# One gathered tile of 128 edges in every 64 is fetched row by row by SP

## The chip, the cores and the metric

The kernel runs on one core of a Trainium2 chip. Time is device microseconds (us) of one execution. The runs of the kernel before took 4148.73, 4151.08 and 4151.92 us; the median is 4151.08.

## What is computed

The reference is one layer of a graph network with a residual. There are 12500 nodes with 32 features and 412500 edges, sorted by their target node.

```python
h = jnp.maximum(_layernorm(x, axis=-1), 0.0)        # 12500 x 32
x_j, x_i = h[src], h[dst]                           # one row per edge
msg = jnp.concatenate([x_i, x_j - x_i], axis=-1)
m = relu(relu(relu(msg @ W1 + b1) @ W2 + b2) @ W3 + b3) @ W4 + b4   # 64, 128, 64, 32 wide
s = segment_sum(m, dst);  cnt = segment_sum(1, dst)
x = x + s / max(cnt, 1)
```

## The kernel before

**Stage one, the tables.** The first layer's product is taken per node and not per edge: `A_tab` holds x_i's part (three bf16 pieces per row that add up to fp32), `B_tab` x_j's part (12500 rows of 64 fp32, 256 bytes each). An edge then needs the sum of one row of each. Both tables are in DRAM.

**Stage two, the groups.** 412500 edges are 3223 tiles of 128 (`P`), and T = 4 tiles make one group of 512 edges; there are G = 806 groups. As the edges are sorted by target, a group touches at most W = 32 neighbouring target nodes. So SP loads one window of 32 rows of `A_tab` for a group (`A_w`, L595 and L596: it loads the window's first node from `base_row` into a register and starts a DMA of 96 rows of 128 bytes from that address). The sources are anywhere, so GpSimd fetches the rows of `B_tab` with one indirect DMA of 128 rows for each tile (`gather`, L143 to L150) into `B_g`.

`B_g`, `A_w` and `idx` have U = 16 buffers, one per group, used in a ring. Step g of an engine uses buffer u = g modulo 16. SP may load `A_w` of group g when PE has finished the first-layer product of group g - 16 (`z1_ready`, L594). GpSimd may gather group g when ScalarE has written the row numbers of that group (`idx_ready`, L145), which it does right after the ReLU of group g - 16 (L677, then L136).

**PE's step** (L602 on) works on several groups at once, each a layer further on: L610 the last layer of group g - 4, L615 and L617 the third layer of g - 2, L624 the sum over edges of g - 3, L631 the second layer of g - 1, then the first layer of g: L637 multiplies the one-hot matrix `OT` with the window `A_w` after a wait for `a_in[u]`, and L640 adds the four tiles of `B_g`, transposed by a product with the identity, after a wait for `b_in[u]`. L648 transposes the one-hot matrix of the next group. VectorE makes the one-hot matrices (L698, L703) and adds the result (L693), ScalarE does the ReLUs (L662, L672, L677).

**The loops.** `groups` (L578 to L586) writes the steps of the first 16 groups out one after another, then runs a rolled loop of 48 turns with 16 steps each (groups 16 to 783), then writes out the last 22. Here a "turn" is one pass of that loop: 16 groups, 64 tiles. In the rolled steps g is a value in a register; `isinstance(g, int)` is true only in the written-out ones. Each engine runs its own copy of the loop, in the order of the code, and waits on semaphores for the others.

The waits on `b_in[u]` count 16 for each gather that has landed. The whole sequence of stage two is under the branch of a flag; another branch does the same slowly for edges that are not sorted densely enough and doesn't run here.

Of the kernel before, what the change touches and what calls it, by code (L numbers as in the profile page):

```python
# [21 lines left out]
def build(nc, x, src, dst, W1, b1, W2, b2, W3, b3, W4, b4, out):  # L22
    fp32, bf16, i32 = mybir.dt.float32, mybir.dt.bfloat16, mybir.dt.int32
# [3 lines left out]
    P = 128  # L27
    N, D = x.shape
# [17 lines left out]
    T = 4  # L46
    GE = T * P
# [6 lines left out]
    U = 16  # L54
    GP = U - 1
    GL = (G - U) // U
# [4 lines left out]
    NT = -(-E // P)  # L61
# [3 lines left out]
    def dram(name, shape, dt):  # L65
        return nc.dram_tensor(name, shape, dt, kind="Internal").ap()

    A_tab = dram("A_tab", (N * 3, H1), bf16)
    B_tab = dram("B_tab", (N, H1), fp32)
# [4 lines left out]
    with ctx:  # L74
        def sb(name, shape, dt=fp32):
            return ctx.enter_context(nc.sbuf_tensor(name, shape, dt))

        def sem(name):
            return ctx.enter_context(nc.semaphore(name))
# [27 lines left out]
        eps_c = sb("eps_c", [P, 1])  # L107
        flag_i = sb("flag_i", [1, 1], i32)
        idx = sb("idx", [P, U, T], i32)
        B_g = sb("B_g", [P, U, T, H1])  # L110


# [19 lines left out]
        b_in = [sem(f"b_in{u}") for u in range(U)]  # L132
# [3 lines left out]
            nc.scalar.activation(idx[:, u, :], src_T[:, bass.ds(g, 1), :].rearrange("p g j -> p (g j)"),  # L136
                                 ACT.Copy).then_inc(idx_ready, 1)

        def tiles(g):

            return min(T, NT - g * T) if isinstance(g, int) else T

        def gather(pool, g, u):  # L143

            pool.wait_ge(idx_ready, g + 1)  # L145
            pool.sem_inc(turn, 1)
            for j in range(tiles(g)):
                nc.gpsimd.indirect_dma_start(  # L148
                    out=B_g[:, u, j, :], out_offset=None, in_=B_tab[:, :],
                    in_offset=bass.IndirectOffsetOnAxis(ap=idx[:, u, j:j + 1], axis=0)).then_inc(b_in[u], 16)  # L150
# [391 lines left out]
        def unless_zero(eng, s, count):  # L542

            if not isinstance(count, int) or count > 0:
                eng.wait_ge(s, count)

        with nc.If(flag == 0):
            fast = ExitStack()
            with fast:
# [3 lines left out]
                def fsem(name):  # L553
                    return fast.enter_context(nc.semaphore(name))
# [11 lines left out]
                y = bank[7][0:DX, 0:W]  # L566

                a_in = [fsem(f"a_in{u}") for u in range(U)]
                ones_set = fsem("ones_set")
                o_ready, ot_ready, otc_ready = fsem("o_ready"), fsem("ot_ready"), fsem("otc_ready")  # L570
                z1_ready, behind_dstready, z3_ready, seg_ready = fsem("z1_ready"), fsem("behind_dstready"), fsem("z3_ready"), fsem("seg_ready")
# [3 lines left out]
                def live(g):  # L575
                    return not isinstance(g, int) or 0 <= g < G

                def groups(eng, step, first=0, after=0):  # L578

                    for g in range(first, U):  # L580
                        step(g, g % U)
                    with eng.Fori(1, GL) as i:
                        for u in range(U):
                            step(i * U + u, u)
                    for g in range(GL * U, G + after):
                        step(g, g % U)  # L586
# [3 lines left out]
                @fblock.sync  # L590
                def _(sp):
                    def step(g, u):

                        unless_zero(sp, z1_ready, g - U + 1)  # L594
                        first = sp.value_load(base_row[0:1, bass.ds(g, 1)], min_val=0, max_val=N - W)  # L595
                        sp.dma_start(A_w[:, u, :], A_tab[bass.ds(first * 3, KA), :]).then_inc(a_in[u], 16)  # L596
                    sp.wait_ge(A_out, 16 * KC)
                    groups(sp, step)

                @fblock.gpsimd  # L600
                def _(pool):
                    groups(pool, lambda g, u: gather(pool, g, u), first=GP)  # L602

                @fblock.tensor
                def _(pe):
                    def step(g, u):
                        if live(g - 4):
                            pe.wait_ge(segc_ready, g - 3)
                            unless_zero(pe, acc_done, g - 4)
                            nc.tensor.matmul(y, w4[:], seg_sb[:], start=True, stop=True).then_inc(y_ready, 1)  # L610
                        if live(g - 2):
                            b = (u - 2) % 2
                            pe.wait_ge(h2_ready, g - 1)
                            unless_zero(pe, h3_ready, g - 3)
                            nc.tensor.matmul(z3[b][:, 0:T * H3], ones_b[:], b_k[:, 0:1, :].to_broadcast([3, T, H3]), start=True, stop=False)  # L615
                            for j in range(T):
                                last = nc.tensor.matmul(z3[b][:, j * H3:(j + 1) * H3], h2[:, b, j * P:(j + 1) * P], w3[:],  # L617
                                                        start=False, stop=(j == T - 1))
                            last.then_inc(z3_ready, 1)
                        if live(g - 3):  # L620
                            s, b = (u - 3) % U, (u - 3) % 2
                            pe.wait_ge(h3_ready, g - 2)
                            for j in range(T):
                                last = nc.tensor.matmul(seg[b], h3[:, b, j, :], O[:, s, j, :, 0],  # L624
                                                        start=(j == 0), stop=(j == T - 1))
                            last.then_inc(seg_ready, 1)
                        if live(g - 1):
                            b = (u - 1) % 2
                            pe.wait_ge(h1_ready, g)
                            unless_zero(pe, h2_ready, g - 2)  # L630
                            nc.tensor.matmul(z2[b][:, :], w2[:], h1[:, b, :], start=True, stop=True).then_inc(behind_dstready, 1)  # L631
                        if live(g):
                            b = u % 2
                            pe.wait_ge(otc_ready, g + 1)
                            pe.wait_ge(a_in[u], (g - u) * (16 // U) + 16)
                            unless_zero(pe, h1_ready, g - 1)
                            nc.tensor.matmul(z1[b][0:H1, :], A_w[:, u, :], OT[:, b, :], start=True, stop=False)  # L637
                            pe.wait_ge(b_in[u], (g - u) * (16 * T // U) + 16 * tiles(g))
                            for j in range(T):
                                last = nc.tensor.matmul(z1[b][0:H1, j * P:(j + 1) * P], B_g[:, u, j, :], ident[:],  # L640
                                                        start=False, stop=(j == T - 1))
                            last.then_inc(z1_ready, 1)
                        if live(g + 1):
                            s = (u + 1) % U
                            pe.wait_ge(o_ready, g + 2)
                            unless_zero(pe, otc_ready, g + 1)
                            for j in range(T):
                                last = nc.tensor.transpose(ot_ps[0:KA, j * P:(j + 1) * P],  # L648
                                                           O[:, s, j, :, :].rearrange("p w k -> p (w k)"), ident[:])
                            last.then_inc(ot_ready, 1)  # L650
                    groups(pe, step, first=-1, after=4)

                @fblock.scalar
# [53 lines left out]
        with nc.Else():  # L707
            gen = ExitStack()
            with gen:
# [3 lines left out]
                def gsem(name):  # L713
                    return gen.enter_context(nc.semaphore(name))
# [25 lines left out]
                low_set, tab_zero, ids_in, clip_ready, rows_in, g_chain = (  # L740
                    gsem("low_set"), gsem("tab_zero"), gsem("ids_in"), gsem("clip_ready"), gsem("rows_in"), gsem("g_chain"))
# [220 lines left out]
```

## Time and profile before

| | |
|---|---|
| median of three runs | 4151.08 us |
| profiled execution, its own time | 4148.98 us |
| its span | 4147.2 us |
| PE busy, matmuls | 4034.7 us, 97% |
| GpSimd busy | 3079.1 us, 74% |
| ScalarE busy | 1632.2 us, 39% |
| VectorE busy | 1174.1 us, 28% |
| granted TensorE clock, mean | 0.970 |

A busy share is that of the whole span. SP has no busy time in the table, as all of its instructions count as issuing. PE's matmuls overlap with the loads of their weights, and a PE that is shown as busy isn't at its peak. In the rows, PEld is the weight load of PE, and a q behind an engine's name (SPq) is its sequencer. "Issue" is idle time for which the profile shows no releaser.

### The profile page before, as it was taken

To read this page: it belongs to the slowest core of one execution; us is meant where nothing else is said; L and a number is where in the kernel's file an instruction comes from. 1 tells how busy PE (TensorE), PEld (TensorE's weight loads), DVE (VectorE), ACT (ScalarE), POOL (GpSimd) and SP (SyncE) were. 2 spreads that over 40 slices of the span, in tenths; PEclk is the share of its full clock that TensorE was granted. 3 is DMA by queue.
4 is the path that set the end of the run, shared out by engine and by line. 5 is a ranking of instruction groups with operands and counts; after the bars stand their busy time and mean duration, and the time that the engine had idled before them with its cause. 6 is when DMAs were issued, how large, how long until landed. Compare 5 with 4: busy or idle time off the path is not lost. (4 is left out here: it accounts for less than half of the span.)

```text
span 4147.2 us, 91152 instructions
## 1 busy us (share of the span) xinstructions
PE 4034.7 (97%) x27708; PEld 2768.7 (67%) x27708; DVE 1174.1 (28%) x2541; ACT 1632.2 (39%) x4099; POOL 3079.1 (74%) x3251
## 2 busy tenths in 40 slices
PE   6899999999999999999999999999999999999998
PEld 4577777776666666666666666666666666666666
DVE  4222222222222222222222222222222222222222
ACT  3344444444333333333333333333333333333334
POOL 4777777777777777777777777777777777777774
PEclk7899999999999999999999999999999999999998
DMA  4211111111111111111111111111111111111111
GB/s 139 49 29 29 29 29 29 29 29 29 29 29 29 29 29 29 29 29 29 29 29 29 29 29 29 29 28 29 29 28 29 29 29 28 29 29 29 29 29 31
DMA packets 199388, 132.90 MB, mean 32 GB/s; under 512 B 143066, under 2 KB 145455, under 8 KB 198902
## 3 DMA queue, kind: packets, MB, share of 16 engines
q0 software_dynamic: 103136, 105.82, 13.5%
q1 hardware_dynamic: 96122, 26.65, 2.9%
q8 instruction: 17, 0.28, 0.0%
q14 instruction: 17, 0.14, 0.0%
q10 hardware_dynamic: 96, 0.02, 0.0%
HBM read 120.97 MB, written 9.60 MB: 31 GB/s over the span
## 5 line engine op out<-in xcount | busy, mean ns | idle before, releaser
L148 POOL DMA_INDIRECT B_g<-B_tab,idx x3223 | 3058.5, 949 | 1014.5 <-issue 978.4
L703 DVE CAST OT<-bank 96x512 bf16<-96x512 f32 x806 | 553.6, 687 | 2617.0 <-PE bank L648 2617.0
L640 PE MATMUL bank<-ident,B_g 128*64 128x128 f32 x6448 | 890.6, 282 | 39.3 <-DMA B_g<-B_tab,idx 16.8
L631 PE MATMUL bank<-h,w 64*128 64x512 f32 x1612 | 906.5, 642 | 0.0
L617 PE MATMUL bank<-w,h 128*128 128x64 f32 x6448 | 891.8, 281 | 0.0
L640 PEld LDWEIGHTS bank<-ident,B_g 128*64 128x64 f32 x6448 | 733.0, 140 | 202.9 <-DMA B_g<-B_tab,idx 175.9
L617 PEld LDWEIGHTS bank<-w,h 128*128 128x128 f32 x6448 | 781.1, 191 | 99.3 <-issue 6.3
L672 ACT ACTIVATE h<-bank,b2c 128x512 f32<-128x512 f32 x806 | 554.2, 688 | 695.3 <-PE bank L631 695.3
L662 ACT ACTIVATE h<-bank 128x256 f32<-128x256 f32 x806 | 309.6, 384 | 1082.6 <-PE bank L617 1080.9
L677 ACT ACTIVATE h<-bank 64x512 f32<-64x512 f32 x806 | 476.6, 591 | 619.2 <-PE bank L640 618.7
L648 PE MATMUL bank<-ident,O 128*96 128x128 f32 x3224 | 533.0, 289 | 24.5 <-DVE O L698 24.5
L624 PE MATMUL bank<-O,h 128*65 128x32 f32 x6448 | 495.6, 224 | 0.0
L637 PEld LDWEIGHTS bank<-OT,A_w 96*64 96x64 bf16 x806 | 85.5, 106 | 613.0 <-issue 611.8
L698 DVE TENSOR_TENSOR O<-rel_T,iota_w 128x384 f32<-128x384 f32 x806 | 451.4, 560 | 0.0
L624 PEld LDWEIGHTS bank<-O,h 128*65 128x65 f32 x6448 | 446.7, 139 | 0.1
L648 PEld LDWEIGHTS bank<-ident,O 128*96 128x96 f32 x3224 | 323.0, 129 | 168.8 <-issue 143.5
L637 PE MATMUL bank<-OT,A_w 96*64 96x512 bf16 x806 | 325.5, 404 | 0.8 <-DVE OT L703 0.8
L631 PEld LDWEIGHTS bank<-h,w 64*128 64x128 f32 x1612 | 237.6, 185 | 36.2 <-ACT h L677 0.4
L615 PE MATMUL bank<-b_k,ones_b 3*128 3x256 bf16 x806 | 226.8, 281 | 0.6 <-ACT h L672 0.6
L693 DVE TENSOR_TENSOR big<-bank,big 33x32 f32 x806 | 147.7, 183 | 260.2 <-issue 249.4
L610 PEld LDWEIGHTS bank<-seg_sb,w 65*33 65x33 f32 x1612 | 114.0, 110 | 153.9 <-issue 152.3
L610 PE MATMUL bank<-seg_sb,w 65*33 65x32 f32 x1612 | 204.1, 209 | 0.6 <-ACT seg_sb L667 0.6
(75 smaller groups left out, 686.5 us busy)
## 6 DMA issues: line engine op xcount, KB each, us to landing
B_g<-B_tab,idx POOLq DMA_INDIRECT x3223
A_w<-A_tab SPq DMA_DIRECT2D x806, 12.0 KB
A_tab<-A_p SPq DMA_DIRECT2D x2, 1125.0 KB
big<-zeros SPq DMA_DIRECT2D x5, 322.3 KB
out_dram<-o_sb SPq DMA_DIRECT2D x10, 156.2 KB
big<-in_src SPq DMA_DIRECT2D x1, 1536.0 KB
big<-in_dst SPq DMA_DIRECT2D x1, 1536.0 KB
B_tab<-B_sb SPq DMA_DIRECT2D x2, 750.0 KB
```

Of the source, the lines that this page charges most:

```text
L148: nc.gpsimd.indirect_dma_start(out=B_g[:, u, j, :], out_offset=None, in_=B_tab[:, :], in_offset=bass.IndirectOffsetOnAxis(ap=idx[:, u, j:j ...
L610: nc.tensor.matmul(y, w4[:], seg_sb[:], start=True, stop=True).then_inc(y_ready, 1)
L617: last = nc.tensor.matmul(z3[b][:, j * H3:(j + 1) * H3], h2[:, b, j * P:(j + 1) * P], w3[:], start=False, stop=(j == T - 1))
L624: last = nc.tensor.matmul(seg[b], h3[:, b, j, :], O[:, s, j, :, 0], start=(j == 0), stop=(j == T - 1))
L631: nc.tensor.matmul(z2[b][:, :], w2[:], h1[:, b, :], start=True, stop=True).then_inc(behind_dstready, 1)
L637: nc.tensor.matmul(z1[b][0:H1, :], A_w[:, u, :], OT[:, b, :], start=True, stop=False)
L640: last = nc.tensor.matmul(z1[b][0:H1, j * P:(j + 1) * P], B_g[:, u, j, :], ident[:], start=False, stop=(j == T - 1))
L648: last = nc.tensor.transpose(ot_ps[0:KA, j * P:(j + 1) * P], O[:, s, j, :, :].rearrange("p w k -> p (w k)"), ident[:])
L672: nc.scalar.activation(h2[:, b, :], z2[b][:, :], ACT.Relu, bias=b2c[:]).then_inc(h2_ready, 1)
L677: nc.scalar.activation(h1[:, b, :], z1[b][0:H1, :], ACT.Relu).then_inc(h1_ready, 1)
L698: nc.vector.tensor_tensor(O[:, s, :, :, :].rearrange("p j w k -> p j (w k)"), rel_T[:, bass.ds(g + 1, 1), :].rearrange("p g j -> p (g j)") ...
L703: nc.vector.tensor_copy(OT[:, b, :], ot_ps[0:KA, :]).then_inc(otc_ready, 1)
```

## The change

In each rolled turn, the last tile (`T - 1`) of the turn's first group (`u == 0`) isn't gathered by GpSimd. SP fetches its 128 rows of `B_tab` one by one:

- At step u = 14 SP starts a DMA of 128 source numbers from `src` in DRAM into `row_ids` in SBUF, for the group two steps later.
- At steps u = 0 to 12 SP loads ten row numbers (eight at the last) from `row_ids` into registers, and starts a DMA of 256 bytes for each, from the loaded address into one partition of `B_g`. It does so behind its load of `A_w` for the same step, and waits for the numbers at u = 0.
- PE waits at u = 0 for these rows on four semaphores, beside the gathers of the group's other three tiles. The count of gathers in buffer 0 is one lower for each rolled turn (`tiles`, `landed`).

The first 16 and the last 22 groups are as before.

```diff
@@ -107,6 +107,8 @@
         eps_c = sb("eps_c", [P, 1])
         flag_i = sb("flag_i", [1, 1], i32)
         idx = sb("idx", [P, U, T], i32)
+        row_ids = sb("row_ids", [1, P], i32)
+        RB = 10
         B_g = sb("B_g", [P, U, T, H1])
 
 
@@ -136,15 +138,24 @@
             nc.scalar.activation(idx[:, u, :], src_T[:, bass.ds(g, 1), :].rearrange("p g j -> p (g j)"),
                                  ACT.Copy).then_inc(idx_ready, 1)
 
-        def tiles(g):
-
-            return min(T, NT - g * T) if isinstance(g, int) else T
+        def tiles(g, u):
+
+            if isinstance(g, int):
+                return min(T, NT - g * T)
+            return T - 1 if u == 0 else T
+
+        def landed(g, u):
+
+            if not isinstance(g, int):
+                return (g - u) * (16 * tiles(g, u) // U) + 16 * T
+            turns = range(u, g + 1, U)
+            return 16 * sum(T - 1 if u == 0 and 1 <= n < GL else tiles(t, u) for n, t in enumerate(turns))
 
         def gather(pool, g, u):
 
             pool.wait_ge(idx_ready, g + 1)
             pool.sem_inc(turn, 1)
-            for j in range(tiles(g)):
+            for j in range(tiles(g, u)):
                 nc.gpsimd.indirect_dma_start(
                     out=B_g[:, u, j, :], out_offset=None, in_=B_tab[:, :],
                     in_offset=bass.IndirectOffsetOnAxis(ap=idx[:, u, j:j + 1], axis=0)).then_inc(b_in[u], 16)
@@ -566,6 +577,8 @@
                 y = bank[7][0:DX, 0:W]
 
                 a_in = [fsem(f"a_in{u}") for u in range(U)]
+                ids_in, row_turn = fsem("row_ids_in"), fsem("row_turn")
+                row_in = [fsem(f"row_in{k}") for k in range(4)]
                 ones_set = fsem("ones_set")
                 o_ready, ot_ready, otc_ready = fsem("o_ready"), fsem("ot_ready"), fsem("otc_ready")
                 z1_ready, behind_dstready, z3_ready, seg_ready = fsem("z1_ready"), fsem("behind_dstready"), fsem("z3_ready"), fsem("seg_ready")
@@ -594,8 +607,21 @@
                         unless_zero(sp, z1_ready, g - U + 1)
                         first = sp.value_load(base_row[0:1, bass.ds(g, 1)], min_val=0, max_val=N - W)
                         sp.dma_start(A_w[:, u, :], A_tab[bass.ds(first * 3, KA), :]).then_inc(a_in[u], 16)
+                        if not isinstance(g, int) and u * RB < P:
+                            if u == 0:
+                                sp.wait_ge(ids_in, g * (16 // U))
+                                sp.sem_inc(row_turn, 1)
+                            rows = range(u * RB, min(u * RB + RB, P))
+                            ids_of = nc.values_load_multi_w_load_instructions(
+                                row_ids[0:1, rows[0]:rows[-1] + 1], engines=[mybir.EngineType.SP],
+                                min_val=0, max_val=N - 1, skip_runtime_bounds_check_because="node numbers are below N")[1]
+                            for p, n in zip(rows, ids_of):
+                                sp.dma_start(B_g[p:p + 1, 0, T - 1, :], B_tab[bass.ds(n, 1), :]).then_inc(row_in[p % 4], 16)
+                        if u == U - 2 and (not isinstance(g, int) or g < U):
+                            sp.dma_start(row_ids[:], src[bass.ds((g + 2) * GE + (T - 1) * P, P)].rearrange("(o e) -> o e", o=1)).then_inc(ids_in, 16)
                     sp.wait_ge(A_out, 16 * KC)
                     groups(sp, step)
+                    sp.wait_ge(ids_in, 16 * GL)
 
                 @fblock.gpsimd
                 def _(pool):
@@ -635,7 +661,10 @@
                             pe.wait_ge(a_in[u], (g - u) * (16 // U) + 16)
                             unless_zero(pe, h1_ready, g - 1)
                             nc.tensor.matmul(z1[b][0:H1, :], A_w[:, u, :], OT[:, b, :], start=True, stop=False)
-                            pe.wait_ge(b_in[u], (g - u) * (16 * T // U) + 16 * tiles(g))
+                            pe.wait_ge(b_in[u], landed(g, u))
+                            if not isinstance(g, int) and u == 0:
+                                for k in range(4):
+                                    pe.wait_ge(row_in[k], g * (P * 4 // U))
                             for j in range(T):
                                 last = nc.tensor.matmul(z1[b][0:H1, j * P:(j + 1) * P], B_g[:, u, j, :], ident[:],
                                                         start=False, stop=(j == T - 1))
```

## Rows read from the trace of the kernel before

**Rows 1.** The page: span, busy time of each engine, DMA queues.

```profile
span 4147.2 us, 91152 instructions
PE 4034.7 (97%) x27708; PEld 2768.7 (67%) x27708; DVE 1174.1 (28%) x2541; ACT 1632.2 (39%) x4099; POOL 3079.1 (74%) x3251
...
q0 software_dynamic: 103136, 105.82, 13.5%
q1 hardware_dynamic: 96122, 26.65, 2.9%
q8 instruction: 17, 0.28, 0.0%
```

**Rows 2.** The stretches view: columns in its first line, one early and one late stretch.

```profile
core 0: us, PE busy (x) PEld busy (x) DVE busy (x) ACT busy (x) POOL busy (x), PEclk, DMA share, GB/s
500.00:1000.00 500.00, 499.67 (x3604) 351.22 (x3604) 147.50 (x318) 206.59 (x531) 378.56 (x399) 1.00 0.16 29
2500.00:3000.00 500.00, 493.45 (x3400) 335.71 (x3399) 138.23 (x300) 194.90 (x500) 378.14 (x400) 0.98 0.16 29
```

**Rows 3.** Line L637 in three stretches: count, ns min/median/max, first and last start.

```profile
L637 PE MATMUL bank<-OT,A_w x32: 403/403/403, 201.5 to 347.5; 96*64 96x512 bf16 x32
...
L637 PE MATMUL bank<-OT,A_w x400: 403/403/634, 1993.5 to 3992.0; 96*64 96x512 bf16 x134
...
L637 PE MATMUL bank<-OT,A_w x38: 403/403/403, 3917.0 to 4103.7; 96*64 96x512 bf16 x38
```

**Rows 4.** The waits, 1200 to 3900 us: who for whom, total us, times, longest.

```profile
PEld bank L640 <- DMA B_g<-B_tab,idx: 149.5, 404, 0.8
```

**Rows 5.** The groups by line: count, busy us, mean ns, idle before and its cause.

```profile
L148 POOL DMA_INDIRECT B_g<-B_tab,idx x3223 | 3058.5, 949 | 1014.5 <-issue 978.4 <-DMA B_tab<-B_sb 32.1 <-ACT idx L136 3.7
...
L640 PE MATMUL bank<-ident,B_g 128*64 128x128 f32 x6448 | 890.6, 282 | 39.3 <-DMA B_g<-B_tab,idx 16.8
```

**Rows 6.** Line L148 over the whole span, columns as in rows 3.

```profile
L148 POOL DMA_INDIRECT B_g<-B_tab,idx x3223: 940/944/1425, 59.4 to 4099.3; - x190
```

**Rows 7.** SP's waits from 1996 to 2796 us, columns as in rows 4.

```profile
SPq L595 <- PE bank L640: 597.2, 159, 4.8
```

**Rows 8.** SP's instructions of lines L595 and L596, columns as in rows 3.

```profile
L595 SPq FUSED_REGOPS  x1574: 46/152/161, 122.3 to 4024.3; - x197
L595 SPq TENSOR_LOAD <-base_row x806: 262/268/283, 122.0 to 4024.0; - x162
L595 SPq SEQ_ASSERT  x806: 18/18/18, 122.6 to 4024.5; - x162
...
L596 SPq FUSED_REGOPS  x806: 46/51/56, 122.6 to 4024.6; - x162
L596 SPq MOVE A_w<-A_tab x806: 29/29/45, 122.7 to 4024.7; - x162
L596 SPq DMA_DIRECT2D A_w<-A_tab x806: 317/322/362, 122.8 to 4024.7; - x162
```

**Rows 9.** Instructions that lines L545 and L582 stand for, on PE and SP.

```profile
L545 PEldq EVENT_SEMAPHORE  x3974: 51/51/51, 124.8 to 4112.0; - x199
L545 SPq ALU_OP  x672: 32/33/55, 141.3 to 3904.7; - x168
...
L582 SPq MOVE  x1: 29/29/29, 139.9 to 139.9; - x1
```

**Rows 10.** SP's small DMAs: tiles b_row and b_k, then the output's line L937.

```profile
L249 SPq DMA_DIRECT2D b_row<-in_L_gnn_b x1: 252/252/252, 11.2 to 11.2; - x1
L250 SPq DMA_DIRECT2D b_row<-in_L_gnn_b x1: 252/252/252, 11.5 to 11.5; - x1
...
L266 SPq DMA_DIRECT2D b_k<-b_p x3: 589/590/613, 33.9 to 35.1; - x3
DMA to landing us min/median/max: 2.2/2.3/10.8
...
L937 SPq DMA_DIRECT2D out_dram<-o_sb x10: 269/270/344, 4121.0 to 4143.9; - x10
```

## Prediction

> **What bounds the kernel now.** I read first how full each engine is, then whether that changes over the span, then who waits for whom, and last SP's own instructions, because the change loads SP.
>
> PE is busy for 97% of the span and GpSimd for 74% [rows 1]; by that alone PE would be the bound. The stretches say otherwise. From 500 to 1000 us PE is busy for 499.67 us and runs 3604 matmuls; from 2500 to 3000 us it runs 3400 at nearly the same clock (1.00 and 0.98) [rows 2]. So PE is the bound early and something holds it back later. The matmul that opens a group (L637) gives the two speeds: early 31 intervals in 146.0 us, 4.71 us a group or 75.4 us a turn of 16 groups; later 399 intervals in 1998.5 us, 5.01 us a group or 80.1 us a turn [rows 3]. What holds it is the gather: PE's weight load of B_g waited 149.5 us in 404 of 539 groups [rows 4]. And GpSimd has no rest that a wait explains: 3223 gathers of 949 ns, each after some 0.3 us of "issue" [rows 5]; the 4039.9 us between the first and the last start, over 3222 intervals, are 1.254 us each [rows 6], 64 in a turn 80.2 us. GpSimd's gather cadence is the bound from about 900 us on; PE's floor is 4.8 us a turn below it.
>
> SP waits most of the time. In the 800 us from 1996 on (ten turns) it waited 597.2 us for PE [rows 7], so its own work is 202.8 us, 20.3 us in a turn, and some 60 us of a turn are free. This is the budget that the change spends.
>
> **GpSimd's part.** 48 of the 3223 gathers go, one in each rolled turn: 48 x 1.254 = 60.2 us, if GpSimd stays the bound. PE's floor doesn't stop this: 63 x 1.254 = 79.0 us a turn is still above 75.4. PE's extra waits, four in a turn of 51 ns each [rows 9], are 0.2 us inside PE's 4.8 us of slack: nothing as long as PE isn't the bound, 10 us in all if it were.
>
> **SP's part.** Each turn adds 128 one-row DMAs, 13 loads of row numbers (12 of ten, one of eight), one DMA of numbers and a wait. Nothing in the trace is a one-row DMA from a loaded address, so I put it together. A_w's DMA, also from a loaded address, has three instructions of its own on L596: FUSED_REGOPS 51 ns, MOVE 29 ns, DMA 322 ns [rows 8]. All 806 have the MOVE, so it isn't shared. The DMA itself depends on its shape: two 256 B rows into one partition took 252 ns each at fixed addresses, starting 0.3 us apart, and a loaded address hardly adds, as the output DMAs with 270 ns show [rows 10]. The third small DMA of [rows 10], b_k, is also 256 B into one partition and took 590, but both of its sides have one dimension more (2 x 64); the new rows have the form of b_row (1 x 64). I take 252, 322 as the case's upper end, and 590 as the outer one. Between SP's instructions there is a gap: a step of A_w has 46 + 268 + 152 + 18 + 51 + 29 + 322 + 33 = 919 ns of instructions [rows 8, 9], 14.7 us in 16 steps, against 20.3 measured; the remaining 5.6 us over some 131 instructions are 0.042 us each. A row is then 51 + 29 + 252 + 3 x 42 = 458 ns, and 128 of them 58.6 us.
>
> For the loads the trace has only the load of one value, 268 ns [rows 8]. A load of ten lies between two ends: 268 ns (one reply for all) and ten times that. I take the lower end, as the only row is of one whole instruction: 13 x 0.310 = 4.0 us. The number DMA with its address (0.46) and the wait and the increment are together 0.6 us.
>
> SP's turn: 20.3 + 58.6 + 4.0 + 0.6 = 83.5 us. That is more than GpSimd's 79.0 and more than the 80.1 of now, so **SP becomes the bound**, and what was free was 60 us where 63.2 are needed.
>
> Nothing hides this. The rows of a turn go into B_g buffer 0, whose previous reader is the group 16 earlier; SP can start a turn's rows only when PE has finished that group, and PE needs them 15 groups later. Behind the row DMAs stand the A_w loads of the same steps in SP's order, so SP can't run ahead. The circle is: 13 steps with rows (79.2 us), then three steps without rows and the number DMA (4.3 us), beside which the last row lands (2.3 us in the median for a small DMA of [rows 10]) and PE does its four tiles (890.6 us over 806 groups [rows 5], 1.1 us): 3.4 under 4.3, so hidden with 0.9 us to spare. Gathers of later groups run ahead on GpSimd up to the ring's 16 buffers and then wait.
>
> **The sum.** SP enters the rolled loop at 139.9 us [rows 9]; the first rows are issued by 141 + 79.2 = 220 and landed at 222.5, where PE had been at 201.5. The row waits of the 48 turns are 47 turns apart: 47 x 83.5 = 3924.5. From the last of them (group 768) to the end it is 230.2 us now (4147.2 - 3917.0), with 37 intervals of 5.05 us [rows 3]; GpSimd has its lead again, so they go at 4.71: minus 12.4, 217.8 us. Span: 222.5 + 3924.5 + 217.8 = 4364.8. The profiled execution took 4148.98 us, 1.8 above its span and 2.1 under the median of 4151.08; on that footing 4368.7, I say **4368**, 5.2% slower. With an address computed by one 33 ns instruction instead of 51, it is 4260; with 322 ns for the DMA, 9.0 us a turn more, 4800. This is the likeliest case's own range.
>
> **Code on SP.** The rolled loop of SP now has 8 instructions in a step, some 132 in all; it will have some 540. The trace shows 17 packets on the instruction queue q8 in the whole span [rows 1], so loops of the present size aren't read again. A stall for code in every turn would be like a DMA's landing, 2.3 us, or 110 us in all; I leave it out of the sum and keep it in the range. The Trainium skill (Runtime: NRT & Kernel Launch, Instruction fetch mechanics) says that most engines hold 512 instructions and that a taken branch to a page outside that window waits for a fetch. No row here shows such a wait; with it the estimate would be 4480.
>
> **Rivals.**
> 1. *The load of ten costs by the value* (slower still). A register is read by a round trip, and the 268 ns are paid nearly again for each of the 115 further values of a turn. For it: nothing shows that several values come in one reply. Against it: nothing but the form of the instruction. The price is 0 to 30.8 us a turn; half of that, 15.4, gives 83.5 + 15.4 = 98.9 us and 4368 + 48 x 15.4 = 5107. The Trainium skill (the same section) puts a bulk load of registers at about 200 ns per register, from HBM; by that 23 us a turn, an estimate of 5470.
> 2. *A part is of the outer size*: every value is a load instruction of its own, 128 x 0.310 = 39.7 us in place of 4.0, and 4368 + 48 x 35.7 = 6080; or the DMA takes b_k's 590 ns, 43.3 us a turn more, 6450.
> 3. *Faster: SP fits.* If ten rows share work on SP that A_w's steps pay singly (the MOVE with its gap, 0.071 us), a row is 0.387 us and SP's turn 74.4; GpSimd stays the bound, its 60.2 us come off, and the time is 4091. It decides below 78.8 us a turn, a row of 0.42 us. For it: every one-value step is cut close. Against it: the first 16 steps, written out one after another, have their MOVE too.
> 4. *The rows land late.* 128 separate DMAs of one packet a turn lie on few DMA engines. If the last lands 4 us later than 2.3, it comes past the 0.9 us to spare: 3.1 x 48 = 149, 4517. The hardware queue q1 is only 2.9% busy [rows 1], which speaks against it.
> 5. *No change*: SP's turn comes out at 79, just where the time lost at the start and GpSimd's gain cancel: 4151.
>
> **Chances.** The forecast has 42%, the rivals in order 30, 6, 11, 7 and 4%. By these: faster 11%, same 4%, slower 85% (0.2%, 8.3 us, is about what can be told from no change here). The range goes from rival 3 (4088) over the forecast to somewhat above the middle of rival 1 (5250, 0.16 us a value): it holds the forecast, rivals 3, 4 and 5, and about three fifths of rival 1, some 8 in 10. It is wide because the load of ten values has no row.
>
> **What would show it.** Of SP: its waits for PE gone from the loop, its A_w DMAs of one buffer 83.5 us apart; the one-row DMA at 252 to 270 ns with one FUSED_REGOPS and one MOVE; TENSOR_LOAD x 48 x 13 = 624 more, at 268 ns (a median near 2 us is rival 1, 6144 of them rival 2). Of GpSimd: 3175 gathers, and waits for idx, which it hardly has now. Of PE: one long wait a turn ahead of the B_g weight load in every sixteenth group, and L637 4.71 us apart between them. If SP still waits for PE in each turn, the forecast is wrong and rival 3 or 5 holds.

## The result and the profile after

The changed kernel took 5147.77 us in the median of four runs (5144.31 to 5163.0), the kernel before 4151.5. The ratio is 1.2404 with a 95% interval of 1.2388 to 1.242: 996 us slower, where 217 were forecast.

The page of the changed kernel: the span, the busy time of the engines, the granted TensorE clock in 40 slices of the span, and two DMA queues.

```profile
span 5142.9 us, 110546 instructions
PE 4204.4 (82%) x27708; PEld 2943.5 (57%) x27708; DVE 1177.6 (23%) x2541; ACT 1631.5 (32%) x4099; POOL 3064.1 (60%) x3203
...
PEclk6788888888878987987888879898788888888988
...
q1 hardware_dynamic: 108508, 28.28, 2.5%
q14 instruction: 303, 2.48, 0.2%
```

PE, at 97% before [rows 1], is at 82% and GpSimd at 60%: neither is the bound. The clock digits fall with PE's idle time (0.846 in the mean, 0.970 before). q14, the other instruction queue, has 303 packets, where the page of the kernel before has 17 (q8, which the prediction read, has 17 in both):

```profile
q14 instruction: 17, 0.14, 0.0%
```

The waits of the changed kernel (who for whom, total us, times, longest):

```profile
POOL B_g L159 <- ACT idx L138: 1030.7, 222, 19.0
PE bank L669 <- DMA B_g<-B_tab: 866.2, 48, 29.5
```

PE waited in each of the 48 rolled turns once for SP's rows, 18.0 us in the mean. The rows themselves land soon: the last one-row DMA starts at 4915.4, and the first product of that buffer follows 1.3 us later:

```profile
L619 SPq DMA_DIRECT2D B_g<-B_tab x6144: 224/228/273, 143.2 to 4915.4; - x199
...
L669 PE MATMUL bank<-ident,B_g x6: 421/421/443, 4916.7 to 4917.8; 128*64 128x128 f32 x6
```

GpSimd, which waited 3.7 us for row numbers before [rows 5], waits 1030.7 us for them, as ScalarE writes them when a buffer is free: it runs ahead and is stopped by its ring. And of SP's waits, which were 597.2 us in ten turns alone [rows 7], this is what is left in the whole span:

```profile
SPq L608 <- PE bank L669: 90.3, 30, 7.5
```

21 of these 30 waits stand behind the rolled loop.

SP is the bound: its turn holds hardly a wait for PE any more, so the lower clock isn't what makes it long. SP's instructions, as count, ns min/median/max, first and last start: L613 runs once a turn, L619 is the one-row DMA, L615 the load of row numbers, L608 the load of a window's first node, L595 the loop's branch. In order: L613 in the whole span; L619 in one step; L615 in the whole span, then two neighbouring loads; L608 in 100 us; one branch.

```profile
L613 SPq EVENT_SEMAPHORE  x48: 17/17/17, 142.0 to 4824.7; - x48
...
L619 SPq FUSED_REGOPS  x10: 37/37/43, 2500.6 to 2504.3; - x10
L619 SPq MOVE B_g<-B_tab x10: 29/29/29, 2500.7 to 2504.4; - x10
L619 SPq DMA_DIRECT2D B_g<-B_tab x10: 227/228/263, 2500.7 to 2504.5; - x10
...
L615 SPq TENSOR_LOAD <-row_ids x624: 533/962/2088, 142.1 to 4911.8; - x156
...
L615 SPq TENSOR_LOAD <-row_ids x1: 952/952/952, 2506.2 to 2506.2; - x1
...
L615 SPq TENSOR_LOAD <-row_ids x1: 2071/2071/2071, 2513.1 to 2513.1; - x1
...
L608 SPq TENSOR_LOAD <-base_row x16: 280/444/462, 2504.9 to 2596.6; - x16
...
L595 SPq COMPARE_BRANCH  x1: 53/53/53, 1929.1 to 1929.1; - x1
L595 SPq FUSED_REGOPS  x1: 56/56/56, 1931.5 to 1931.5; - x1
```

L613 gives the turn: (4824.7 - 142.0) / 47 = 99.63 us, against 83.5 forecast. The ten DMAs of a step stand (2504.5 - 2500.7) / 9 = 0.42 us apart. The load of ten values comes in two sizes, 0.95 and 2.07 us, in turn. L608's load, 268 ns before [rows 8], is 444 in 14 of the 16 steps; behind another load of `A_w`, in the two others, it is 280. And after the branch at 1929.1 the next instruction stands at 1931.5: 2.4 us.

The sum of a turn of SP, forecast against measured (a row 0.412 us: 37 + 29 + 228 ns and three gaps of 0.039):

| part | forecast | measured |
|---|---|---|
| what SP did before, taken as it was | 20.3 | 20.3 |
| 128 rows | 58.6 | 52.7 |
| 13 loads of row numbers | 4.0 | 19.3 |
| numbers' DMA, wait | 0.6 | 0.6 |
| window loads longer, 14 x 0.176 | 0 | 2.5 |
| wait for code after the branch | 0 | 2.4 |
| gaps not told apart | 0 | 1.8 |
| turn | 83.5 | 99.6 |

The loads are six of 0.95, six of 2.07 and one of 0.54 us, and a gap of 0.045 behind each.

### The profile page after: what moved, and what is told of

It reads as the page before. It is cut to its first block and busy times, and to the rows that moved or that the text cites. A ratio compares the mean times of both kernels' runs of the same rounds, so it can differ in the third digit from the quotient of the medians.

```text
span 5142.9 us, 110546 instructions
## 1 busy us (share of the span) xinstructions
PE 4204.4 (82%) x27708; PEld 2943.5 (57%) x27708; DVE 1177.6 (23%) x2541; ACT 1631.5 (32%) x4099; POOL 3064.1 (60%) x3203
## 5 line engine op out<-in xcount | busy, mean ns | idle before, releaser
L159 POOL DMA_INDIRECT B_g<-B_tab,idx x3175 | 3043.5, 959 | 1967.3 <-ACT idx L138 1030.7
L669 PE MATMUL bank<-ident,B_g 128*64 128x128 f32 x6448 | 937.9, 293 | 866.2 <-DMA B_g<-B_tab 866.2
L669 PEld LDWEIGHTS bank<-ident,B_g 128*64 128x64 f32 x6448 | 831.6, 149 | 946.7 <-issue 892.0
L657 PE MATMUL bank<-h,w 64*128 64x512 f32 x1612 | 966.4, 681 | 0.0
L643 PE MATMUL bank<-w,h 128*128 128x64 f32 x6448 | 946.0, 293 | 0.0
L643 PEld LDWEIGHTS bank<-w,h 128*128 128x128 f32 x6448 | 832.2, 202 | 104.2 <-issue 16.9
L677 PE MATMUL bank<-ident,O 128*96 128x128 f32 x3224 | 562.8, 301 | 23.9 <-DVE O L727 23.9
L650 PE MATMUL bank<-O,h 128*65 128x32 f32 x6448 | 521.3, 230 | 0.0
L650 PEld LDWEIGHTS bank<-O,h 128*65 128x65 f32 x6448 | 474.1, 146 | 0.0
L677 PEld LDWEIGHTS bank<-ident,O 128*96 128x96 f32 x3224 | 341.5, 134 | 182.2 <-issue 156.1
```

The costliest lines, as they stand in the source:

```text
L159: nc.gpsimd.indirect_dma_start(out=B_g[:, u, j, :], out_offset=None, in_=B_tab[:, :], in_offset=bass.IndirectOffsetOnAxis(ap=idx[:, u, j:j ...
L677: last = nc.tensor.transpose(ot_ps[0:KA, j * P:(j + 1) * P], O[:, s, j, :, :].rearrange("p w k -> p (w k)"), ident[:])
```

## The experiments

After the trace there were two theories of the load. **By access**: a load costs some 0.13 us and 0.2 us for each access. An access brings four values if they begin at a multiple of 16 bytes, else one. Ten values from byte 0, 80, 160 are 2 accesses of four and 2 of one; from byte 40, 120 they are ten. **By the value, or by what stands ahead**: a price for each value wherever it lies (rival 1 of the prediction), or loads that are slow because they come behind a stream of one-row DMAs.

**No fetch: what the 48 gathers are worth.**

```diff
-                        if not isinstance(g, int) and u * RB < P:
-                            ... (loads and one-row DMAs of SP)
-                                for k in range(4):
-                                    pe.wait_ge(row_in[k], g * (P * 4 // U))
```

> The kernel before with 48 gathers left out (the last tile of the first group of each rolled turn, which then holds old rows) and nothing on SP in their place. Theory: GpSimd's gather cadence of 1.25 us is the bound, so 48 gathers give 60 us: 4091 us. Rival: something else holds PE (a wait on landing, PE's own pace), then the time stays near 4151 us.

4114.11 us against 4166.35 of the kernel before in the same comparison, ratio 0.9884 (0.9863 to 0.9906). GpSimd's gathers (columns as above):

```profile
L159 POOL DMA_INDIRECT B_g<-B_tab,idx x3175: 940/944/1459, 60.0 to 4049.7; - x199
```

They take (4049.7 - 60.0) = 3989.7 us where 3223 took 4039.9 [rows 6]: 50.2 less, and not 60.2. The 48 are gone at 1.254 us each, but the 3174 intervals that are left are 1.257 us in the mean and not 1.254, which is the other 10 us. Why they are 3 ns longer wasn't shown. GpSimd is the bound of the kernel before, as forecast, and the gain that the change was to bring is 39 to 57 us by the interval.

**All loads and no row DMA.** The edit takes the one-row DMAs and PE's waits for them out.

```diff
-                            for p, n in zip(rows, ids_of):
-                                sp.dma_start(B_g[p:p + 1, 0, T - 1, :], B_tab[bass.ds(n, 1), :]).then_inc(...)
```

> The changed kernel without its one-row DMAs and PE's waits for them (the tile holds old rows): SP loads all row numbers and does nothing with them. Theory of the access (a load costs about 0.13 us and 0.2 us for each access, four values in one access where the address is a multiple of 16 bytes, else one value): the loads of ten keep 0.95 and 2.07 us in turn, the last of eight 0.54, SP needs some 40 of 79 us of a turn, and the time is as without the fetch, 4091 us. Rival, the loads are slow because they stand behind one-row DMAs: all loads of ten fall to one short value, and base_row's load to 268 ns in both theories. Also, the loop's code is near 150 instructions, so the 2.5 us after the branch of each turn go.

4097.38 us in one run, and for its main question a miss: the trace has no load on L615 at all, the unused loads were dropped when the kernel was built. What it shows is SP with neither the loads nor the one-row DMAs. L608's load from 1000 to 3000 us, and SP's two neighbouring instructions at one branch:

```profile
L608 SPq TENSOR_LOAD <-base_row x407: 262/268/442, 1003.9 to 2999.6; - x136
...
L595 SPq COMPARE_BRANCH  x1: 45/45/45, 1968.2 to 1968.2; - x1
L595 SPq FUSED_REGOPS  x1: 56/56/56, 1968.5 to 1968.5; - x1
```

L608's load is back at 268 ns in the median; the 442 stands once a turn, behind the DMA of the 128 numbers, which is still there. After the branch SP goes on within 0.3 us (1968.2 to 1968.5) in place of 2.4. So the additions to SP's turn go with the code and DMAs of the rows; this run can't tell these two apart.

**Twelve values a load.**

```diff
-        RB = 10
+        RB = 12
```

> Twelve values a load in place of ten (RB = 12), eleven loads a turn, all at multiples of 16 bytes. Theory of the access: 0.13 + 3 x 0.2 = 0.74 us a load, 8.5 us a turn in place of 19.3, SP's turn 88.6 us, time 5148 - 48 x 10.8 = 4630 us. Rival, a price by the value (18.7 us over 128 values, 0.15 us each): 5130 to 5148 us.

4616.0 us (4613.09 to 4617.78), ratio 1.1074 (1.1056 to 1.1093). L615 in the whole span, then L613:

```profile
L615 SPq TENSOR_LOAD <-row_ids x528: 529/755/768, 142.1 to 4384.7; - x176
...
L613 SPq EVENT_SEMAPHORE  x48: 17/17/17, 142.1 to 4310.9; - x48
```

Every load of twelve takes 0.755 us, less than the shorter size of a load of ten, and the turn is (4310.9 - 142.1) / 47 = 88.7 us: 10.9 us shorter with the same 128 values. The price isn't by the value alone.

**The numbers one word further on.**

```diff
-                                row_ids[0:1, rows[0]:rows[-1] + 1], ...
+                                row_ids[0:1, rows[0] + 1:rows[-1] + 2], ...
-                            sp.dma_start(row_ids[:], src[...]...)
+                            sp.dma_start(row_ids[:, 1:P + 1], src[...]...)
```

> The row numbers stand one word further on in SBUF, so no load of ten or eight begins at a multiple of 16 bytes. Theory of the access: twelve loads of 2.07 us and one of 1.66, 27.1 us a turn in place of 19.3, time 5148 + 48 x 7.8 = 5520 us. Rival, a price by the value or by the place in the turn: no change, 5148 us.

5518.28 us (5507.36 to 5521.28), ratio 1.3233 (1.3211 to 1.3255):

```profile
L615 SPq TENSOR_LOAD <-row_ids x624: 1665/2073/2097, 143.0 to 5287.1; - x156
...
L613 SPq EVENT_SEMAPHORE  x48: 17/17/17, 142.9 to 5193.2; - x48
```

Now all loads of ten take the long size and that of eight 1.67 us; the turn is (5193.2 - 142.9) / 47 = 107.5 us. The count of instructions and values is that of the changed kernel; only the place differs. The sizes give the access: (2.07 - 1.67) / 2 = 0.20 us for one value more; (0.755 - 0.54) = 0.21 us for four values more. So where the load begins at a multiple of 16 bytes four values come for the price of one elsewhere.

**One row of each load.** The loads must be used to stay, so the first DMA of each load is kept, 13 of 128, and PE waits for these 13.

```diff
-                            for p, n in zip(rows, ids_of):
+                            for p, n in list(zip(rows, ids_of))[:1]:
```

> The changed kernel with 13 of its 128 one-row DMAs a turn (the first of each load; the other rows are old ones), all loads of ten kept. Theory of the access: the loads keep 0.95 and 2.07 us in turn though hardly a one-row DMA is left; SP's turn is 99.4 - 115 x 0.42 - 2.3 (code) = 49 us, so GpSimd is the bound and the time is that of the kernel with no fetch, 4097 to 4114 us. Rival: the loads are slow because they stand behind 128 one-row DMAs; then they fall well under 1 us. base_row's load follows a one-row DMA in every second place still and keeps 0.44 us where it does not follow A_w's DMA directly.

4097.83 us in one run. L615 in the whole span, L608 from 1000 to 3000 us:

```profile
L615 SPq TENSOR_LOAD <-row_ids x624: 532/966/2099, 142.7 to 3850.7; - x156
...
L608 SPq TENSOR_LOAD <-base_row x407: 275/445/460, 1002.2 to 2998.7; - x136
```

The loads of ten keep their sizes with a tenth of the DMAs, so these don't make them slow. L608's load keeps 0.44 us, though, with a single one-row DMA ahead of it. That much, 0.18 us, is a price of the first load behind such a DMA, and the number of these DMAs doesn't matter.

**128 rows from fixed addresses.**

```diff
-                                sp.dma_start(B_g[p:p + 1, 0, T - 1, :], B_tab[bass.ds(n, 1), :]).then_inc(...)
+                                sp.dma_start(B_g[p:p + 1, 0, T - 1, :], B_tab[p:p + 1, :]).then_inc(...)
```

> The changed kernel with its 128 one-row DMAs a turn from fixed addresses (rows 0 to 127 of the table, wrong rows) and no loads of row numbers. Theory: SP's instructions are the cost, not the transfers: a row is 0.228 + 0.05 us, 35 us a turn, SP's turn is 20.3 + 2.8 + 35.6 + 0.6 = 59 us, PE waits for no row, and the time is 4097 to 4114 us. Rival, late landing: 128 transfers of one packet on one queue land late whatever the address; then PE's waits of 18 us at the group of the rows stay and the time stays above 4300 us. The loop has some 260 instructions: the wait of 2.5 us after its branch goes.

4099.43 us, ratio 0.9871 (0.9855 to 0.9887). The row DMA, SP's waits from 2000 to 2800 us, and the instruction queue:

```profile
L616 SPq DMA_DIRECT2D B_g<-B_tab x6144: 214/252/462, 141.6 to 3852.7; - x199
...
SPq L608 <- PE bank L666: 178.0, 160, 7.2
...
q14 instruction: 19, 0.16, 0.0%
```

All 128 transfers of a turn are there, and PE has no wait for one in the whole span; SP waits for PE for 178 us in some ten turns. The transfers cost nothing here, SP's instructions do. L608's load is 0.43 us here too (median from 1000 to 3000 us), so its longer time doesn't come from the loaded addresses. q14 has 19 packets, with 261 instructions of SP in a turn of the trace, and after the branch SP goes on within 0.3 us.

**A lean SP.** Rows from loaded addresses again, twelve numbers a load, and one load for the first nodes of four windows, with no bounds instructions.

```diff
+                            if u % 4 == 0:
+                                quad[:] = nc.values_load_multi_w_load_instructions(base_row[0:1, bass.ds(g, 4)], ...)[1]
+                            first = quad[u % 4]
```

> All rows fetched by SP, and its instructions cut: twelve row numbers a load, and the first nodes of four windows in one aligned load with no bounds instructions. Theory: SP's turn is 88.7 - 11.6 + 2.0 = 79.1 us, and 76.8 if some 490 instructions of the loop no longer are read again in each turn. 79.1 gives 222 + 47 x 79.1 + 218 = 4158 us; 76.8 leaves GpSimd the bound, 4097 to 4114. Rival, SP's instructions aren't what PE waits for: the time stays near the 4616 us of twelve values a load.

4183.14 us (4173.15 to 4190.68), ratio 1.0065 (1.0047 to 1.0083). L622 runs once a turn, L624 loads twelve, L614 loads four:

```profile
L622 SPq EVENT_SEMAPHORE  x48: 17/17/17, 141.6 to 3897.6; - x48
...
L624 SPq TENSOR_LOAD <-row_ids x528: 714/938/956, 141.6 to 3964.6; - x176
...
L614 SPq TENSOR_LOAD <-base_row x192: 327/472/485, 140.7 to 3969.8; - x192
```

One load of twelve behind a load of L614, at 2352.5 us:

```profile
L624 SPq TENSOR_LOAD <-row_ids x1: 755/755/755, 2352.5 to 2352.5; - x1
```

The turn is (3897.6 - 141.6) / 47 = 79.9 us where 79.1 was expected. The median turn of the trace is 79.2; a few longer ones, one of 93.9, raise the mean, and what made them longer stays open. The code is still read again. The load of twelve has 0.94 us for 0.755: L608's load stood ahead of it before and paid the 0.18 us, now it is in most steps the first load behind the row DMAs itself, and where L614's stands ahead it keeps 0.755. SP is still the bound, late in the span by a hair (GpSimd's 63 gathers are 79.0 us) and early by more: with no fetch at all the first fourteen turns take PE's 75.4 us each, here 79.1 or more. Most of the loss is gone.

**Lean, with byte addresses.**

```diff
+                link(nc.vector.tensor_scalar(row_at[:], src_i[:, GE - P:GE], float(H1 * 4), None, ALU.mult))
-                                sp.dma_start(B_g[p:p + 1, 0, T - 1, :], B_tab[bass.ds(n, 1), :]).then_inc(...)
+                                sp.dma_start(B_g[p:p + 1, 0, T - 1, :].bitcast(uint8), B_bytes[bass.ds(n, H1 * 4)]...).then_inc(...)
```

> As the lean one, and the row numbers are multiplied by 256 once ahead of the loop, so that a loaded value is the byte address and the FUSED_REGOPS of each row goes. Theory: a row is 0.34 in place of 0.42 us, some 360 instructions in the loop, SP's turn 66 us; SP waits for PE again, GpSimd is the bound, and the time is that of the kernel with no fetch, 4097 to 4114 us: faster than before by 1 to 1.3%. Rival: the rows come too late for other reasons, or SP's queue disturbs the gathers' landing, and the time stays at 4150 us or more.

4100.22 us (4097.78 to 4102.46) against 4152.09, ratio 0.9875 (0.9859 to 0.9892): 1.25% faster than the kernel before, with all rows fetched. The instructions of a row, SP's waits and PE's for the gathers from 2800 to 3600 us, and the instruction queue:

```profile
L637 SPq MOVE B_g<-B_tab x6144: 29/29/42, 143.5 to 3851.7; - x199
L637 SPq DMA_DIRECT2D B_g<-B_tab x6144: 227/228/288, 143.5 to 3851.8; - x199
...
SPq L627 <- PE bank L688: 101.6, 30, 4.4
...
PEld bank L688 <- DMA B_g<-B_tab,idx: 36.0, 95, 1.2
...
q14 instruction: 254, 2.08, 0.2%
```

A row has two instructions left. SP waits for PE again, some 11 us a turn with a smaller wait on L623, so its own turn is near 68 us where 66 was expected. PE waits for gathers again: GpSimd is the bound, as in the kernel before, with 48 gathers fewer. The ratio is that of the kernel with no fetch (0.9884) within the intervals, so SP's work is hidden. It is hidden although the code is still read again in each turn (254 packets).

## Why the prediction missed the size

**What bounds the kernel before** held: GpSimd's cadence. The kernel without the 48 gathers is faster by 39 to 57 us; the forecast's 60.2 was somewhat high, as the gathers that are left became 3 ns longer each, 10 us in all.

**SP becomes the bound** held, and by the circle that was described: SP's own waits gone, GpSimd stopped by its ring, one wait of PE a turn.

**The step that failed is the load of ten values.** "I take the lower end, as the only row is of one whole instruction: 13 x 0.310 = 4.0 us" came out as 19.3. That is 15.3 of the 16.1 us by which the turn was too short, 734 us over 48 turns of the 779 missing. The forecast put 0 to 30.8 us a turn on rival 1; it was 15.3, its very middle, and that rival's 5107 is close to 5147.77. Its mechanism, a price by the value, wasn't the cause: it would have left the kernel with twelve values a load near 5130 and the shifted one at 5148, and they took 4616 and 5518. That the time of rival 1 came near is luck: with ten values every other load begins at a multiple of 16 bytes, and the short and the long loads together come near half of what a full price for each value would be. Only at the other places does a load grow by the value. The forecast's choice between ends had no ground: a row of one value can't tell how a load of ten grows, and then the middle is the better point than an end.

The Trainium skill (Runtime: NRT & Kernel Launch, Instruction fetch mechanics) has about 200 ns per register for bulk loads from HBM. The runs agree for values that don't begin at a multiple of 16 bytes in SBUF (0.20 us each); where they do, the same 0.2 us brought four.

**The row** was forecast at 458 ns and took 412: its DMA 228 ns and not 252, the address 37 and not 51. That is 5.9 us a turn to the other side, and below the 0.42 us that rival 3 named; it didn't decide, as loads, code and window loads took more than was given back. Rival 3's own ground, a MOVE that rows share, is refuted: each row has its MOVE.

**Code**: the prediction left it out of the sum and kept 2.3 us a turn for it. It is 2.4. The same section of the Trainium skill gives 512 instructions, for most engines, as the window outside which a taken branch waits for a fetch. This kernel's turn has 530 instructions of SP in the trace and is read again, so here the trace agrees. But 344 in the last kernel were read again too (254 packets on q14), and 261 were not (19 packets), so on SP the limit of 512 doesn't hold for this loop. Whether the size alone decides, or also where the loop begins in the code, wasn't tested.

**The window loads** at 0.44 us for 0.27 weren't thought of: 2.5 us a turn.

**Landing** (rival 4) is refuted by the fixed addresses: 128 transfers a turn and no wait for one. In the changed kernel the last row's product starts 1.3 us after its DMA, less than the 2.3 us of the forecast.

**The start**: the last row of the first turn was issued at 233.1 us and not at 220, mostly for the same loads.

**The end**: from the start of the last one-row DMA (4915.4 us) to the end it is 227.5 us, 217.8 forecast. The stretches view of the changed kernel around that last wait:

```profile
core 0: us, PE busy (x) PEld busy (x) DVE busy (x) ACT busy (x) POOL busy (x), PEclk, DMA share, GB/s
4800.00:4894.00 94.00, 79.45 (x563) 55.58 (x562) 23.10 (x51) 31.88 (x83) 61.49 (x65) 0.91 0.13 25
4900.00:4920.00 20.00, 3.29 (x15) 2.49 (x15) 0.30 (x1) 0.69 (x2) 1.08 (x2) 0.50 0.04 7
4920.00:4940.00 20.00, 20.00 (x90) 13.66 (x90) 3.84 (x9) 4.77 (x13) 9.59 (x11) 0.59 0.10 17
4940.00:5001.00 61.00, 61.00 (x443) 42.92 (x441) 18.00 (x39) 25.13 (x66) 46.30 (x49) 1.00 0.16 29
```

After PE's wait the granted clock is 0.50, the 1.2 GHz level, while PE runs 15 matmuls, 0.59 in the next 20 us, and 1.00 after that. In the turns before, the slower matmuls lie inside PE's next wait and cost nothing, as SP hardly waits for PE; after the last one they do. 20 us at 0.59 in place of 1.00 are 8.2 us, an estimate, against the 9.7 us by which the end was longer.

## What to carry to other kernels

Before work is moved to an idle queue, add up its instructions a turn, with the gap behind each, and compare with the idle time there: here 60 us were free and 79 were needed, and a thing that was 1.3% of gain at best became a 24% loss, since the queue also carries what everything else waits for. In these runs registers were loaded cheapest in multiples of four from multiples of 16 bytes, and not straight behind a one-row DMA. Prepare in bulk, once, what the queue would compute for each transfer.

## What the runs showed that was not expected

- SP's load of n values from SBUF: 0.27 us for 1, 0.54 for 8, 0.755 for 12 and 0.95 for 10 at multiples of 16 bytes; 1.67 for 8 and 2.07 for 10 elsewhere (the one value wherever it lies).
- The first load behind a one-row DMA takes 0.18 us longer (0.268 to 0.444), also with A_w's DMA between them (0.755 to 0.94), with a single row or with fixed addresses (0.43), and behind the DMA of 128 numbers into one partition (0.44). Behind A_w's 96-row DMA alone it doesn't. Why stays open.
- A one-row DMA of 256 bytes from a loaded address holds SP for 0.228 us, the 96-row one for 0.322.
- The rolled loop of SP was not read again with 261 instructions a turn and was with 344; the branch then costs 2.4 us.
